# Graph attention in a four-layer graph network: the leaky slope as a maximum on VectorE, the row score as a sum on GpSimd and VectorE

## The diff under test

The slope becomes a maximum of two sums: max(s1 + s2, 0.2*s1 + 0.2*s2), which is 0.2*s1 + max(0.8*s1 + s2, 0.2*s2); the first term is the same along a row and drops out of the softmax. ScalarE makes one scaled copy of `s2` for each batch (`S2S`), the four `relu_part` calls and their bank are gone, and VectorE makes each row block with an addition and a maximum (`l_row`), then adds the mask and takes the row maximum (`u_row`). The row score 0.8*s1 is no longer four small products on TensorE: GpSimd multiplies the normed rows by a folded weight row (`NV`) and adds the two halves, and VectorE sums the remaining 64 columns. GpSimd runs two steps ahead with the joined LSTM output, which has two buffers (`HTG`). All four transposed probability blocks are copied by ScalarE (`gat_pt_copy`, three banks in turn) where VectorE copied two. ScalarE's step ends with the last of these copies, behind `ln_apply`. The diff, without declarations and the renamed buffers:

```diff
@@ -486,19 +490,30 @@
             pipeline(pool, 8, 2, 0, gcn_step, gcn_between)
 
             def gat_step(st):
+                if st.has(2):
+                    ln_scale(pool, st, 2, 1)
                 if st.has(0):
                     b = st.b(0)
-                    if isinstance(b, int) and b == 1:
+                    if isinstance(b, int) and b == 3:
                         pool.wait_ge(h_split, SUB[SKIP + 1])
 
-                    if st.from_(0, 1):
-                        pool.wait_ge(gat["t1"], b)
-                    pool.tensor_tensor(HT, mixed(Chm, st, 0).bitcast(F32), mixed(Clm, st, 0).bitcast(F32),
-                                       ALU.add).then_inc(gat["col"], 1)
-                if st.has(1):
-                    ln_scale(pool, st, 1, 1)
+                    if st.from_(0, 2):
+                        pool.wait_ge(gat["t1"], b - 1)
+                    pool.tensor_tensor(HTG[:, st.ring(0, 2), :], mixed(Chm, st, 0).bitcast(F32),
+                                       mixed(Clm, st, 0).bitcast(F32), ALU.add).then_inc(gat["col"], 1)
+                if st.has(2):
+
+                    b = st.b(2)
+                    pool.wait_ge(ln_normed, NB + b + 1)
+                    if st.from_(2, 1):
+                        pool.wait_ge(gat["s1"], b)
+                    pool.tensor_tensor(NV, N[:, st.ring(2, 4), :, :], gat_v1_row[:, None, :].to_broadcast([P, CH, P]),
+                                       ALU.mult).then_inc(gat["nv"], 1)
+                    pool.wait_ge(gat["nv"], b + 1)
+                    pool.tensor_tensor(NV[:, :, 0:P // 2], NV[:, :, 0:P // 2], NV[:, :, P // 2:P],
+                                       ALU.add).then_inc(gat["nv_half"], 1)
             pool.wait_ge(h_split, SUB[SKIP] + 2 * SKIP)
-            pipeline(pool, 4, 4, 1, gat_step)
+            pipeline(pool, 4, 4, 2, gat_step)
 
             pipeline(pool, 2, 2, 0, lambda st: ln_scale(pool, st, 0, 2))
...
@@ -565,7 +580,8 @@
                     elif kind == "fold":
                         pe.matmul(bk[:, 0:2], tw[:, 0, :], V[:, COL["a"]:COL["a"] + 2], start=True, stop=True)
                         pe.matmul(bk[:, P:2 * P], tw[:, 1, :], tw[:, 2, :], start=True, stop=True)
-                        mm = pe.matmul(bk[:, 2 * P:3 * P], tw[:, 3, :], wo32[:, :], start=True, stop=True)
+                        pe.matmul(bk[:, 2 * P:3 * P], tw[:, 3, :], wo32[:, :], start=True, stop=True)
+                        mm = pe.matmul(bk[:, 3 * P:4 * P], gat_v1_row[:, :], tw[:, 0, :], start=True, stop=True)
                     elif kind == "deg":
                         mm = transposes4(BANKS[g], [deg_rows[:, c * P:(c + 1) * P] for c in range(CH)])
                     elif kind == "dinv":
...
@@ -682,8 +699,11 @@
             def attend(st, s):
 
                 b, r = st.b(4), st.ring(4, 4)
-                pe.wait_ge(s["pt_act"], 2 * b + 2)
-                pe.wait_ge(s["pt_dve"], 2 * b + 2)
+                if s is gat:
+                    pe.wait_ge(gat["pt_act"], 4 * b + 4)
+                else:
+                    pe.wait_ge(att["pt_act"], 2 * b + 2)
+                    pe.wait_ge(att["pt_dve"], 2 * b + 2)
                 if st.from_(4, 1):
                     pe.wait_ge(s["final"], b)
                 for c in range(CH):
...
@@ -709,35 +729,37 @@
                 transposes4(bk + c % 2, [U[:, st.ring(3, 2), c, i * P:(i + 1) * P] for i in range(n)]
                             ).then_inc(s["pt_mm"], 1)
 
+            def gat_probs_t(st, c):
+
+                b = st.b(3)
+                pe.wait_ge(gat["exp"], 4 * b + c + 1)
+                if c == 3 or st.from_(3, 1):
+                    pe.wait_ge(gat["pt_act"], 4 * b + (0, -2, -1, 1)[c])
+                transposes4(4 + c % 3, [U[:, st.ring(3, 2), c, i * P:(i + 1) * P] for i in range(CH)]
+                            ).then_inc(gat["pt_mm"], 1)
+
             def gat_step(st):
                 if st.has(0):
-                    if st.from_(0, 2):
-                        pe.wait_ge(gat["s1"], st.b(0) - 1)
                     back_to_rows(st, gat)
                 if st.has(1):
                     rows_to_col(st, gat, 1)
                 if st.has(4):
                     attend(st, gat)
                 if st.has(3):
-                    probs_t(st, gat, 0, 4)
-                    probs_t(st, gat, 1, 4)
+                    gat_probs_t(st, 0)
+                    gat_probs_t(st, 1)
                 if st.has(4):
                     project_out(st, gat, gat_w[:, :])
                 if st.has(3):
-                    probs_t(st, gat, 2, 4)
-                    probs_t(st, gat, 3, 4)
+                    gat_probs_t(st, 2)
+                    gat_probs_t(st, 3)
                 if st.has(1):
                     b, r = st.b(1), st.ring(1, 2)
                     pe.wait_ge(gat["nt"], b + 1)
                     if st.from_(1, 2):
-                        pe.wait_ge(gat["u"], 4 * b - 4)
-                    pe.matmul(bank[2 + r][:, :], gat_v2[:, :], NT, start=True, stop=True)
-                    if st.has(0):
-                        pe.wait_ge(gat["x_new"], b + 2)
-                    for c in range(CH):
-                        mm = pe.matmul(bank[0][:, c:c + 1], NT[:, c * P:(c + 1) * P], gat_v[:, 0:1],
-                                       start=True, stop=True)
-                    mm.then_inc(gat["proj"], 1)
+                        pe.wait_ge(gat["l"], 4 * b - 4)
+                        pe.wait_ge(gat["scaled"], b - 1)
+                    pe.matmul(bank[2 + r][:, :], gat_v2[:, :], NT, start=True, stop=True).then_inc(gat["proj"], 1)
 
             def l2_step(st):
                 if st.has(2):
...
@@ -955,39 +978,48 @@
                     act.wait_ge(s["out_mm"], b)
                 act.activation(AG, bank[7][:, :], ACT.Copy).then_inc(s["ag"], 1)
 
+            def gat_pt_copy(st, c):
+
+                b = st.b(3)
+                act.wait_ge(gat["pt_mm"], 4 * b + c + 1)
+                if c == 0 and st.from_(3, 1):
+                    act.wait_ge(gat["ag_mm"], b)
+                act.activation(PT[:, :, c * P:(c + 1) * P],
+                               bank[4 + c % 3][:, :].rearrange("p (a b) -> p a b", b=P),
+                               ACT.Copy).then_inc(gat["pt_act"], 1)
+
             def gat_step(st):
-                def relu_part(c):
+                if st.has(2):
 
                     b = st.b(2)
-                    if c == 0:
-                        act.wait_ge(gat["s1_8"], b + 1)
-                    act.wait_ge(gat["u"], 4 * b + c + 1)
-                    if c >= 1 or st.from_(2, 1):
-                        act.wait_ge(gat["v"], 4 * b + c)
-                    act.activation(bank[6][:, :], U[:, st.ring(2, 2), c, :], ACT.Relu, bias=s1x[:, c:c + 1],
-                                   scale=1.0 - SLOPE).then_inc(gat["relu"], 1)
-
-                for c in range(CH):
-                    if st.has(3):
-                        exp_row(st, 3, c, gat)
-                        if c == 3:
-                            pt_copy(st, 3, 2, gat, 4)
-                    if st.has(2):
-                        relu_part(c)
-                    if st.has(4) and c == 2:
-                        attended(st, 4, gat)
-                    if st.has(3) and c == 2:
-                        pt_copy(st, 3, 0, gat, 4)
-                    if st.has(1) and c == 0:
-                        b = st.b(1)
-                        act.wait_ge(gat["t2"], b + 1)
-                        if st.from_(1, 1):
-                            act.wait_ge(gat["proj"], b)
-                        act.activation(NT, bank[1][:, :], ACT.Copy).then_inc(gat["nt"], 1)
+                    act.wait_ge(gat["proj"], b + 1)
+                    if st.from_(2, 1):
+                        act.wait_ge(gat["l"], 4 * b)
+                    act.activation(S2S, bank[2 + st.ring(2, 2)][:, :], ACT.Copy, scale=SLOPE).then_inc(gat["scaled"], 1)
+                if st.has(3):
+                    exp_row(st, 3, 0, gat)
+                if st.has(1):
+                    b = st.b(1)
+                    act.wait_ge(gat["t2"], b + 1)
+                    if st.from_(1, 1):
+                        act.wait_ge(gat["proj"], b)
+                    act.activation(NT, bank[1][:, :], ACT.Copy).then_inc(gat["nt"], 1)
+                if st.has(3):
+                    exp_row(st, 3, 1, gat)
+                    exp_row(st, 3, 2, gat)
+                if st.has(4):
+                    attended(st, 4, gat)
+                if st.has(3):
+                    gat_pt_copy(st, 0)
+                    exp_row(st, 3, 3, gat)
+                    gat_pt_copy(st, 1)
+                    gat_pt_copy(st, 2)
                 if st.has(0):
                     if st.from_(0, 4):
                         act.wait_ge(gat["ag_mm"], st.b(0) - 3)
                     ln_apply(act, st, 0, 1, 4)
+                if st.has(3):
+                    gat_pt_copy(st, 3)
 
             def l2_step(st):
```

(102 more changed lines are left out.)

## The computation

```python
h = jnp.maximum(_layernorm(x, axis=-1), 0.0)      # x: [16, 512, 128]
x = x + _L1_gnn_ref(h, adj, L1_gnn_W, L1_gnn_a)

def _L1_gnn_ref(h, adj_matrix, W, a):
    Wh = jnp.einsum('bnf,fo->bno', h, W)
    a1, a2 = (a[:Fout, 0], a[Fout:, 0])
    s1 = Wh @ a1
    s2 = Wh @ a2
    e = s1[:, :, None] + s2[:, None, :]
    e = jnp.where(e >= 0, e, ALPHA * e)             # ALPHA = 0.2
    e = jnp.where(adj_matrix[None] == 0, -jnp.inf, e)
    attention = jax.nn.softmax(e, axis=-1)
    return jnp.einsum('bij,bjo->bio', attention, Wh)
```

## The kernel as it stood

| | |
|---|---|
| time, median of 3 runs | 900.56 us (900.32 to 901.17) |
| the profiled execution: its own time, its span | 900.09 us, 898.4 us |
| TensorE (PE) busy | 784.8 us, 87% |
| VectorE (DVE) busy | 667.1 us, 74% |
| ScalarE (ACT) busy | 593.3 us, 66% |
| GpSimd (POOL) busy | 239.9 us, 27% |
| mean granted TensorE clock | 0.957 of full |

### Its profile

One profiled execution on the slowest core, in us unless ns is written; L12 is line 12 of the kernel. 1 busy time (PEld: TensorE's weight loads), 2 busy tenths in 40 slices (PEclk: granted clock), 3 DMA queues, 4 the chain that ended last, 5 costly groups with the idle time before them and its releaser, 6 DMA issues.

```text
span 898.4 us, 14212 instructions
## 1 busy us (share of the span) xinstructions
PE 784.8 (87%) x3852; PEld 608.2 (68%) x3852; DVE 667.1 (74%) x1822; ACT 593.3 (66%) x1225; POOL 239.9 (27%) x737
## 2 busy tenths in 40 slices
PE   3988999989999999999579999989887876999986
PEld 2777888767779988777346666657665324777774
DVE  4676886698877778676779999985776564787873
ACT  4343554797767766565379999985665655877773
POOL 4343440000000000010645454415663004323220
PEclk9898999999999999999669999999999886999999
DMA  8400000000000000000000000001000000011101
GB/s 239 114 1 0 0 0 1 1 0 1 0 1 1 1 0 1 1 1 0 0 2 1 1 1 0 0 1 47 1 0 1 0 0 0 24 31 30 35 23 48
DMA packets 21453, 13.73 MB, mean 15 GB/s; under 512 B 750, under 2 KB 19867, under 8 KB 21403
## 3 DMA queue, kind: packets, MB, share of 16 engines
q1 hardware_dynamic: 21402, 13.13, 5.2%
HBM read 8.94 MB, written 4.19 MB: 15 GB/s over the span
## 4 chain that ended last, share of the span: by engine, by line
PE 56%; DVE 14%; issue 11%; ACT 11%; POOL 5%; DVEq 1%; DMA 1%; ACTq 0%; POOLq 0%; SPq 0%
PE bank L309 12%; PE bank L311 11%; PE bank L310 11%; PE bank L691 9%; PE bank L526 6%; PE bank L697 3%; ACT scratch_f L900 3%; DVE scratch_f L1247 2%; ACT scratch_f L302 2%; POOL ln_root L288 1%; ACT scratch_f L909 1%; ACT scratch_f L1056 1%; PE bank L734 1%; DVE z_kept L1459 1%; DVE ln_stats L265 1%
## 5 line engine op out<-in xcount | busy, mean ns | idle before, releaser
L900 ACT ACTIVATE scratch_f<-bank,lstm_bias 128x512 f32<-128x512 f32 (+1 forms) x252 | 147.0, 639 | 22.0 <-PE bank L311 16.2
L526 PE MATMUL bank<-ident,scratch_f 128*128 128x128 f32 x720 | 108.8, 289 | 47.2 <-ACT scratch_f L1056 16.2
L302 ACT ACTIVATE scratch_f<-x_stream,ln_bias,ln_rstd 128x128 f32 (+1 forms) x256 | 105.0, 482 | 47.7 <-POOL ln_bias L294 47.7
L526 PEld LDWEIGHTS bank<-ident,scratch_f 128*128 128x128 f32 x720 | 85.6, 147 | 70.9 <-issue 26.4
L496 POOL TENSOR_TENSOR scratch_f<-col_hi,col_lo 128x512 f32 (+1 forms) x16 | 34.8, 2174 | 320.9 <-DVE col_lo L1263 293.3
L691 PE MATMUL bank<-scratch_f 128*128 128x512 f32 (+3 forms) x256 | 95.0, 514 | 3.8 <-DVE scratch_f L1296 3.8
L309 PE MATMUL bank<-col_hi,scratch_r 128*128 (+2 forms) x252 | 93.6, 371 | 5.2 <-ACT scratch_f L900 3.5
L309 PE MATMUL bank<-scratch_r 128*128 128x512 f32 (+4 forms) x224 | 84.7, 378 | 12.0 <-DVE state_lo L1263 8.6
L309 PE MATMUL bank<-adjT_hi,scratch_r 128*128 128x512 f32 x192 | 80.3, 418 | 14.8 <-DVE scratch_r L1401 8.3
L310 PE MATMUL bank<-col_lo,scratch_r 128*128 (+2 forms) x252 | 92.8, 368 | 0.0
L311 PE MATMUL bank<-col_hi,scratch_r 128*128 (+2 forms) x252 | 92.5, 367 | 0.0
(11 more groups left out here) (187 smaller groups left out, 1830.9 us busy)
## 6 DMA issues: line engine op xcount, KB each, us to landing
x_stream<-in_x SPq DMA_DIRECT2D x16, 256.0 KB, 5.4
out_x<-x_stream SPq DMA_DIRECT2D x16, 256.0 KB, 2.3
adj_rows<-in_adj SPq DMA_DIRECT2D x2, 1024.0 KB, 5.6
scratch_f<-in_L_gnn_Whh SPq DMA_DIRECT2D x1, 768.0 KB, 9.6
scratch_f<-in_L_gnn_W SPq DMA_DIRECT2D x2, 128.0 KB, 2.2
scratch_f<-in_L_gnn_Wqkv SPq DMA_DIRECT2D x1, 192.0 KB, 2.5
scratch_f<-in_L_gnn_Wg SPq DMA_DIRECT2D x2, 64.0 KB, 5.4
gat_w<-in_L_gnn_W SPq DMA_DIRECT2D x1, 64.0 KB, 1.8
```

The costliest lines, as they stand in the source:

```text
L302: i = act.activation(N[:, st.ring(lag, ring), c, :], X[:, bass.ds(b, 1), c, :].rearrange("p o d -> p (o d)"), ACT.Relu, bias=nbias[:, r, c ...
L526: mm = pe.transpose(bank[bk][:, i * P:(i + 1) * P], s, ident[:, :])
L900: i = act.activation(tile_view(TG[:, k, g, :], p), tile_view(bank[4 * k + g], p), ACT.Tanh, bias=lstm_bias[:, p - 1, g:g + 1], scale=1.0 i ...
```

## Measured

The kernel now needs 5.0% more time.

| | before | after |
|---|---|---|
| time, median | 900.87 us (900.32 to 902.58) | 946.41 us (945.39 to 948.18) |
| ratio, 95% interval | 1 | 1.0504 (1.048 to 1.0528) |
| span of the profiled execution | 898.4 us | 943.5 us |
| TensorE busy, whole span | 784.8 us | 788.6 us |
| VectorE busy, whole span | 667.1 us | 656.9 us |

A forecast was written before the change was run, and what follows sets the result against it. The prediction took a loop through ScalarE, VectorE and GpSimd as the bound: 12.1 against 9.9 us in fourteen steps, +31 us, less 3 us from filling and draining, gave 929 us, range 916 to 946.

The forecast's parts named there:

- the old step of 9.9 us is also a ring: Graph attention's steady step before: a loop through ScalarE, VectorE and GpSimd is as long as TensorE's chain, 9.9 us.
- less work on the full engines does not shorten the step: Graph attention: TensorE sheds 0.80 and about 0.6 us, VectorE two copies, but the loop stays and lengthens.
- the new ring is 12.1 us: Graph attention's changed step: scaled copy, VectorE to statistics, GpSimd, ln_apply and last copy sum to 12.1 against 9.9 us.
- fourteen steps cost 31 us: Graph attention steps 2 to 15 hold the whole longer loop, adding 31 us.
- The term for GpSimd: GpSimd's part of the new loop, the same chain as before, between statistics and ln_apply: 3.5 us.
- VectorE's term: VectorE's part of the new loop, up to the statistics: 3.5 plus four more full-width passes of 0.61, 5.9 us.
- From the scaled copy to the first pass: Start of the new loop, from ScalarE's scaled copy to VectorE's l_row(0) of the same step: 0.6 us.
- GpSimd's new products fall in its idle time.: Graph attention on GpSimd: the new products fit in idle time; no cost was put on them.
- filling and draining give back 3 us: Graph attention's filling and draining steps lose ReLUs and TensorE work and may give back 3 us.
- more is lost if TensorE's clock drops: Graph attention: TensorE idles over 3 us per step; a clock drop there loses more, so the range leans upward.
- The rival: Graph attention: VectorE does not wait for its own step's scaled copy, so no loop closes; 884 us; chance of faster 0.07.
- the rival's idea of what TensorE could do: Graph attention without a closed loop: TensorE's shorter step of about 8.7 us sets the pace, 17 us less.

The follow-up runs named there:

- the fastest variant: The changed kernel with VectorE's x_new and statistics ahead of the row passes, and the row score's sum ahead of both: 898.3 us, ratio 0.9949.

## Afterwards

### Why the forecast found the cause and missed the size

The main cause of the 5% is a closed ring through three engines that the change lengthened. In each step ScalarE makes the scaled copy of s2, VectorE's row passes wait for it, the layer norm statistics stand behind seven of these passes and x_new in VectorE's order, GpSimd makes the factors from the statistics, ScalarE applies them and makes one more copy, and only then comes the next scaled copy. The trace of the changed kernel has these pieces end to end: 0.76 + 6.16 + 3.82 + 1.55 + 0.48 = 12.77 us for a step of 12.76 us, against 9.90 us before. The proof is order alone: with x_new and the statistics moved ahead of the row passes, and no operation changed, the time fell from 946.4 to 909.2 us and the step to 10.29 us; with VectorE's sum of the row score moved ahead of them too, it fell to 898.3 us and 9.66 us.

Point by point:

- **That the old step of 9.9 us is also a ring.** Right. The prediction saw that ahead of `ln_apply` ScalarE waited 0.25 us for GpSimd in every step of the kernel before, and that ReLU, row passes, statistics, factors, `ln_apply` and exponential add up to the same 9.9 us as TensorE's chain. The changed kernel bears this out: its ring adds up in the same way, while TensorE fell from 94% busy in the stage (92.64 of 99.06 us) to 72% (101.49 of 140.38 us).
- **That less work on the full engines does not shorten the step.** Right. ScalarE's busy time per step fell from 9.04 to 8.07 us, VectorE's from about 9.1 to 8.3 us, and neither set the pace.
- **That the new ring is 12.1 us, so that fourteen steps cost 31 us.** This step of the forecast failed, in size: three terms of the sum were too small. The ring is 12.77 us, and from batch 1 to 15 the marks show 39.95 us. The term for GpSimd was put at 3.5 us, measured in the old step, and is 3.82: the first of its small operations lasts 0.59 us instead of 0.20. VectorE's term was put at 5.9 us and is 6.16, since the new `l_row` passes start 0.66 us apart and not 0.61. From the scaled copy to the first pass it is 0.76 us and not 0.6. The forecast named three additions (`l_row`) and three mask passes (`u_row`) ahead of the statistics; the program has four and three, seven passes against three before, so the four more that its sum used are right.
- **"GpSimd's new products fall in its idle time."** Right in the steady steps of the changed kernel, where GpSimd still idles 4.9 us ahead of the factors. Wrong in the first filling step: there the products stand ahead of the next factors and start them 2.36 us later, and the step is 1.96 us longer. In the kernel with the statistics moved ahead they wait 3.31 us for their one buffer, and the factors wait behind them.
- **Put at nothing: what the new passes do to GpSimd.** The 0.59 us does not come from the products. The new `u_row` reads both its tensors from SBUF where the old one read PSUM, and such a pass and a GpSimd operation hold each other up. With VectorE's additions, which read PSUM, put between the statistics and `u_row(3)`, that first operation took 0.20 us again, and a later one beside `u_row(3)` took 0.56; the time stayed at 946.8 us. The Trainium skill, page "SBUF — State Buffer", section "Who interferes with whom", states that a VectorE instruction with two SBUF inputs contends with a GpSimd instruction that reads SBUF, and that one with at most one SBUF input, outside the two-port modes, does not; these traces agree with both halves, with 0.59 against 0.20 us.
- **That filling and draining give back 3 us.** Wrong; this term failed too. The first filling step lost 1.96 us. By the first `ln_apply` of the third layer 1.45 us had come back (43.44 against 44.89 us), and the end of the span stands at +45.1, so nothing was left of it.
- **Left out: what a new tile does to everything allocated behind it.** Three microseconds were lost before graph attention began. The kernel before with nothing but an unused tile of 464 bytes added lost the same 3.0 us there and took 904.1 us in all, where the kernel before took 901.7 beside it.
- **That more is lost if TensorE's clock drops.** It dropped, to a mean of 0.73 of full in some steps, and cost nothing: a step at 0.73 and one at 0.98 both took 12.77 us. The clock was the reason for a range that reached up to 946 us, so that the measured 946.4 fell so near its end is luck.
- **The rival, that VectorE does not wait for the scaled copy of its own step,** fell at once: in the changed kernel VectorE idles 3.2 to 4.5 us ahead of its first row pass; in four of the seven such waits from 480 to 580 us the trace names the scaled copy as what ended them, and in three it names nothing. But the rival's idea of what TensorE could do was sound. With the ring opened and the score's sum also moved forward, four steps in a row took 8.7 us each, and the kernel 898.3 us.

The 45 us thus divide into 3 us from the moved tiles, 2 us in the first filling step, and 40 us in fourteen steps of a ring 2.85 us longer. Of those 2.85 us, 2.2 were forecast. The rest is the ring's excess over its forecast terms, 12.77 against 12.05 us unrounded: 0.32 on GpSimd, 0.26 on VectorE, and 0.16 between the scaled copy and the first pass, less 0.02 on the last copy. Of the 17 us by which the forecast fell short (28 foreseen, 45 measured), the ring makes 9, the moved tiles 3, the first filling step 2, and the 3 us that filling and draining were to give back the rest.

### What to carry to other kernels

Before taking work off the fullest engine, follow each wait backwards through the program order of every engine until it returns to where it began; if the pieces add up to the length of a step, that ring sets the pace, and it is shortened by moving work out from between its waits, not by making less of it. In a software pipeline, what the next step depends on (here x_new and the layer norm statistics) belongs ahead of what waits for another engine in the same step: that order alone was worth 37 us, and with the score's sum also ahead 48 us. Once the ring is open, look next at single buffers and at what stands behind a wait in the order of a lightly used engine.

### What the runs showed of the hardware that was not expected

- **VectorE and GpSimd stop each other, in both directions and for whole operations.** A four-element GpSimd operation that starts beside a 0.69 us pass with two SBUF tensors lasts to its end (0.59 us instead of 0.20). A 0.69 us pass beside GpSimd's 2.1 us sum lasts 1.78 us, until 0.55 us after the sum's end. In the fastest variant even a VectorE operation on four elements, 0.17 us when it runs alone, lasted as long as GpSimd's sum in six steps in a row:

```profile
523.01 2.11 POOL L502 TENSOR_TENSOR scratch_r_words<-col_hi,col_lo 128x512 f32 x1
523.04 2.11 DVE L1405 TENSOR_SCALAR soft_bias<-row_top 128x4 f32<-128x4 f32 x1
```

  The section of the Trainium skill named above ("SBUF — State Buffer", "Who interferes with whom") calls this an exclusive lock held for the whole instruction, and counts `tensor_scalar` among the VectorE operations that can take it in their faster modes. The 2.11 us on both engines agree.
- **Where tiles lie changes TensorE's pace a little.** With all later tiles moved by 464 bytes per partition, the matmuls of the first layer stood about 0.233 us apart instead of 0.227 at the full clock, a batch took 7.64 instead of 7.52 us, and the whole kernel 0.24% more (0.08 to 0.41%). Which tile's place matters was not tried.
- **A lower TensorE clock cost nothing where something else set the pace.** In the changed kernel steps at a mean granted clock of 0.73 and 0.98 lasted the same 12.77 us. In the fastest variant the steps took 8.7 us until VectorE's small operation fell behind GpSimd's sum, and then 10.35 us for six steps, three of them at 1.00 and three at 0.83 to 0.84.
